# One attention's output bias row is issued ahead of an expert's weights instead of behind them

### Which function is being tuned?

```python
    x = x + _L0_xattn_ref(_layernorm(x, axis=-1), ctx_1024, ...)
    x = x + _L0_ffn_ref(_layernorm(x, axis=-1), ...)
    x = x + _L1_xattn_ref(_layernorm(x, axis=-1), ctx_1024, ctx_1024, mask_1x1xSxS2_ik0, ..., L1_xattn_bo)
    x = x + _L1_ffn_ref(_layernorm(x, axis=-1), L1_ffn_router_w, L1_ffn_up_w, L1_ffn_down_w)
    ...
def _L1_xattn_ref(q, k, v, mask, wq, bq, wk, bk, wv, bv, wo, bo):
    ...                                   # 16 heads of 16, 77 keys, softmax
    return ctx @ wo + bo                  # bo: the bias row of the change
```

### Which lines change?

The loads of the third region are `third` (the two weight transfers of network 4, an expert of the second layer), `b_bo` (the bias row, 1 KB) and `prefetch("c")` (the third layer's attention weights, 1 MB). The change issues `b_bo` first.

```diff
-            r.run([third, b_bo, prefetch("c"), xb, Part(sync=biases.sync), f1, exponentials_table(), f1_over,
+            r.run([b_bo, third, prefetch("c"), xb, Part(sync=biases.sync), f1, exponentials_table(), f1_over,
                    Part(sync=rest_of_third), xc, hidden, f2, Part(gpsimd=keep), exponentials_table(), f2_over,
                    Part(sync=rows_of_fourth), xd, f3, Part(sync=store)])
```

### What does the profiler show before the change?

The page is one execution under the profiler, slowest core; times in us unless marked ns, Lnnn a source line. Parts: engine busy times, 40 slices in busy tenths (PEclk is TensorE's granted clock), DMA queues, the critical chain, the costliest instruction groups (busy, mean ns, idle before and its releaser), DMA issues.

```text
span 580.1 us, 11906 instructions; the slowest of 8 cores (570.9 to 580.1 us)
## 1 busy us (share of the span) xinstructions
PE 547.1 (94%) x4570; PEld 449.9 (78%) x4570; DVE 390.3 (67%) x835; ACT 353.8 (61%) x768; POOL 125.5 (22%) x135
## 2 busy tenths in 40 slices
PE   7999899999999999799699999998989999999986
PEld 6777799986644444386478999997788999998774
DVE  4778646667899998005344788875765788775757
ACT  2465656742476777743325877765458888875560
POOL 0485455211000000003980000002992000000000
PEclk9999999999999999999669999999899999999998
DMA  7885100006940000009776165455044354400000
GB/s 207 230 238 173 47 1 2 2 9 193 282 146 2 2 1 2 1 1 278 237 176 197 24 225 190 146 182 173 28 147 146 114 177 146 146 2 1 1 2 18
DMA packets 44230, 62.31 MB, mean 107 GB/s; under 512 B 7727, under 2 KB 37260, under 8 KB 43982
## 3 DMA queue, kind: packets, MB, share of 16 engines
q1 hardware_dynamic: 44174, 61.56, 34.2%
HBM read 57.83 MB, written 5.03 MB: 108 GB/s over the span
## 4 chain that ended last, share of the span: by engine, by line
PE 39%; DVE 9%; DMA 2%; ACT 2%; issue 1%; SPq 1%; DVEq 0%
PE ps L1644 10%; PE ps L1646 10%; PE ps L1645 10%; PE ps L458 3%; PE ps L438 2%; DMA b_bo_rows<-in_b_bo 2%; SPq L2406 1%; PE ps L1357 1%; PE ps L195 1%; PE ps L415 1%; PE ps L1353 1%; DVE xc_k_diag L636 1%; DVE f_high L1918 0%; DVE f_low L1922 0%; DVE f_high L1913 0%
## 5 line engine op out<-in xcount | busy, mean ns | idle before, releaser
L1797 DVE TENSOR_TENSOR gated_hl<-ps,gated_hh 128x256 fp32r<-128x256 f32 x128 | 54.3, 424 | 53.1 <-ACT ps L1731 43.0
L2331 DVE TENSOR_REDUCE self_mp<-ps 128x1 f32<-128x512 f32 x128 | 81.3, 685 | 5.6 <-PE ps L2198 2.9
L2303 ACT ACTIVATE self_pr<-ps 128x1024 f32<-128x1024 f32 x64 | 65.4, 1025 | 26.2 <-PE ps L2264 26.2
L1644 PE MATMUL ps<-gated_w2h,gated_hh 128*128 128x256 f32 x256 | 72.9, 285 | 1.6 <-DVE gated_hl L1797 1.6
L1644 PE MATMUL ps<-gated_xh,gated_w1h 128*128 128x256 f32 x256 | 72.8, 284 | 0.6 <-DVE gated_xl L1787 0.4
L1645 PE MATMUL ps<-gated_w2l,gated_hh 128*128 128x256 f32 x256 | 72.4, 283 | 0.0
L1645 PE MATMUL ps<-gated_xl,gated_w1h 128*128 128x256 f32 x256 | 72.4, 283 | 0.0
L1646 PE MATMUL ps<-gated_w2h,gated_hl 128*128 128x256 f32 x256 | 72.4, 283 | 0.0
L1646 PE MATMUL ps<-gated_xh,gated_w1l 128*128 128x256 f32 x256 | 72.4, 283 | 0.0
L1644 PEld LDWEIGHTS ps<-gated_w2h,gated_hh 128*128 128x128 f32 x256 | 49.1, 192 | 2.2 <-DVE gated_hl L1797 2.0
L1644 PEld LDWEIGHTS ps<-gated_xh,gated_w1h 128*128 128x128 f32 x256 | 49.1, 192 | 1.2 <-DVE gated_xl L1787 0.8
(11 more groups left out here) (375 smaller groups left out, 1284.6 us busy)
## 6 DMA issues: line engine op xcount, KB each, us to landing
raw<-in_f_w SPq DMA_DIRECT2D x38, 1024.0 KB, 7.6
raw<-in_fa_w SPq DMA_DIRECT2D x2, 1024.0 KB, 14.1
self_kk<-self_keys SPq DMA_DIRECT2D x1, 2048.0 KB, 14.9
bias_table<-bias_by_offset SPq DMA_DIRECT2D x2, 616.0 KB, 10.1
x_tok<-in_x_rows SPq DMA_DIRECT2D x4, 256.0 KB, 6.0
square_a_sb<-in_square_a SPq DMA_DIRECT2D x1, 1024.0 KB, 9.3
rows_a<-in_rows_a SPq DMA_DIRECT2D x1, 1024.0 KB, 11.6
square_slots<-in_square_s SPq DMA_DIRECT2D x1, 1024.0 KB, 17.7
```

What stands on the lines that cost most here:

```text
L1644: pe.matmul(out, st_h, mv_h, start=first, stop=False, skip_group_check=True)
L1797: dve.tensor_tensor(hl[:, f % RING, :], full, hh[:, f % RING, :].bitcast(F32), ALU.subtract).then_inc(h_split, 1)
L2303: act.activation(pr[:, step // 2 % 2, :, heads[0]:heads[0] + 2, :].rearrange("p k h q -> p h k q"), m.ps[:, 2 * (step % 2):2 * (step % 2) ...
L2331: dve.tensor_reduce(mp[:, g % 2, i, j, half:half + 1], source, AX, ALU.max).then_inc(misc_free, 1)
```

### How fast was the old version?

| what | before |
| --- | --- |
| time, median of 3 (range) | 583.07 us (582.17 to 583.15) |
| profiled execution, its own time | 581.91 us |
| its span on the slowest core (core 3) | 580.1 us |
| spans of cores 0 to 7 | 576.4, 577.6, 570.9, 580.1, 577.7, 574.4, 575.3, 574.5 us |
| mean granted TensorE clock of cores 0 to 7 | 0.978, 0.979, 0.988, 0.974, 0.976, 0.985, 0.979, 0.991 |
| busy, TensorE matmul / VectorE / ScalarE / GpSimd | 94% / 67% / 61% / 22% |
| DMA of the bias row, share of the chain that ended last | 2% |

### Faster or slower?

New time over old: 0.9869, so faster.

| what | before | after |
| --- | --- | --- |
| time, median | 582.62 us (4 runs) | 575.28 us (4 runs, 574.5 to 577.33) |
| ratio, 95% interval | | 0.9869, 0.9848 to 0.9890 |
| profiled execution, its own time | 581.91 us | 575.40 us |
| span of its slowest core | 580.1 us (core 3) | 573.6 us (core 2) |
| spans, mean of the eight cores | 575.9 us | 570.6 us |

The forecast was 572.0 us, range 568.5 to 578.5. The first three runs of the kernel before had a median of 583.07 us, with the fourth it is 582.62. The program is the same on every engine but for the place of one DMA on SyncE. First the page after, the slowest core: busy TensorE, and the chain that ended last, in which the bias row's DMA (2% before) no longer appears.

What follows compares the result with a forecast made beforehand. The prediction took core 3, the slowest, to be held by TensorE's wait for the bias row and the low clock behind it: 4.6 + 7.1 + about 1, about 12.5 us; 11 us off 583.07 gave 572.0 us, range 568.5 to 578.5.

Steps and rivals of the forecast that it cites:

- The row should land about 276 us, narrowly early: Second layer's attention, core 3: 2 MB less ahead of the bias row saves about 7 us, against 4.6 us needed.
- 4.6 us of idle time, 7.1 us from the clock, about 1 us behind it: Core 3's gains: TensorE's wait for the row, half clock up to the projection, then projection and norm; together about 12.5 us.
- Most of this should reach the end: Expert network behind the attention: bound by TensorE, first two experts' weights split well ahead, so most of 12.5 us survives.
- Cores with a shorter wait have less to win and become the slowest: Core 4, 2.4 us shorter in the profile, idled only 1.7 us and should win about 9; hence 11 us off.
- the row might still wait behind what was queued before the barrier: Rival: 4 MB queued earlier keeps stall and low clock, expert's weights come later; about 585 us; slower by over 0.2%: 0.03.
- The middle case: Remaining TensorE idle time of 1 to 2 us before the bias product may keep the low clock: 578 to 580 us.

### Why was the prediction right in kind and its gain half again too large?

**The cause.** Forecast were 11 us less, measured 7.3 (582.62 to 575.28 us, ratio 0.9869). Before, TensorE stood still for a 1 KB bias row that was queued behind 2 MB of an expert's weights (1.6 to 5.8 us, 3.6 us in the mean of the cores), and then ran the rest of the attention wholly or partly at half clock, which cost another 4.2 us in the mean. With the row issued first both are gone on all eight cores, and the attention is 8.1 us shorter. Loading the row a region earlier, with the weights back in first place, took 575.0 us, ratio 0.9835 (0.9802 to 0.9867, against 0.9848 to 0.9890 with the change); so it is the row's arrival and not the weights' order.

**"The row should land about 276 us, narrowly early": right in effect.** No core waits for it. The trace shows no landing time for it, so the margin stays open. Priced were the bytes ahead of it (2 MB at 300 GB/s, 7 us); what the traces show is that SyncE also came to issue it late. On core 3 it did so 6.3 us behind the barrier before (271.41 against 265.10), as the issue of the first weight transfer alone took 4.4 us, and at once after (265.74 against 265.79). With the row behind one of the two transfers four of eight cores still waited 1.4 to 2.9 us, and on these it was issued 4.1 to 5.6 us behind the barrier; so on them both transfers had to be out of its way. The Trainium skill, DMA: Bandwidth & Descriptors, section "Queues, rings and completion order", says that each DMA engine consumes its descriptors in ring order, but that completion is not first in, first out per issuing engine. With one transfer less in front the idle time fell from 3.6 to 1.1 us in the mean of the cores, which fits the first half; no run here shows the second.

**"4.6 us of idle time, 7.1 us from the clock, about 1 us behind it": right on core 3.** It measured 4.6, 6.8 and 1.5 us, together 13.0 from the barrier to the expert network, for 12.5 forecast. That the clock is a cost of its own was shown with the row late as before and TensorE kept busy in the wait with 26 small matmuls: at 2.0 us more time up to the bias product the kernel took 579.1 us, ratio 0.9944, and bias product to projection 8.3 us instead of 12.7.

**"Most of this should reach the end": the first step that failed.** I took the expert network to be bound by TensorE and GpSimd's split of its first two experts (each fp32 weight into a high and a low part) to be well ahead. It was not, even in the trace of before: on core 3 it ended 3.0 us ahead of the network's first matmul, and on cores 2, 5, 6 and 7 1.1 to 3.0 us behind it. And the split does not move with the attention: on core 3 it ended at 303.4 us before and 302.9 after. The network, however, now starts at 294.1 instead of 306.4, in the midst of it. VectorE's routing steps then run beside GpSimd and take longer. VectorE's timeline, core 2 after the change, and then core 3 of a kernel in which GpSimd splits only a few columns of the second expert's weights; the same two operations:

```profile
304.71 1.35 DVE L2025 TENSOR_TENSOR r_gt<-r_gt,r_eq 128x128 f32<-128x128 f32 x1
306.83 1.08 DVE L2034 TENSOR_TENSOR r_g<-r_ex,r_rank 128x16 f32<-128x16 f32 x1
```

```profile
307.43 0.29 DVE L2032 TENSOR_TENSOR r_gt<-r_gt,r_eq 128x128 f32<-128x128 f32 x1
308.58 0.17 DVE L2041 TENSOR_TENSOR r_g<-r_ex,r_rank 128x16 f32<-128x16 f32 x1
```

GpSimd on core 2 at the same time; each of VectorE's two steps starts within 0.3 us behind one of these and ends within 0.2 us of its end (305.90 and 307.89):

```profile
304.61 1.29 POOL L1748 TENSOR_TENSOR gated_w2l<-raw,gated_w2h 128x512 fp32r<-128x512 f32 x1
...
306.61 1.28 POOL L1748 TENSOR_TENSOR gated_w2l<-raw,gated_w2h 128x512 fp32r<-128x512 f32 x1
```

TensorE, which needs gated_hl from VectorE behind them, waits for it 2.9 us in all on core 2 and 2.6 us on core 3, where it was 0.8 us on core 3 before. The traces of all seven kernels of this case, 56 cores, put it in order. From the network's first matmul it takes, in the median (range), to the third layer's attention and to the end:

| GpSimd's split ends, counted from the network's start | cores | the network alone, us | to the end, us |
| --- | --- | --- | --- |
| before it | 14 | 93.4 (93.3 to 93.8) | 272.4 (272.3 to 275.2) |
| 0 to 4 us behind it | 15 | 94.0 (93.9 to 95.9) | 273.1 (273.0 to 274.9) |
| 4 to 8 us behind it | 14 | 94.6 (94.0 to 94.6) | 273.5 (273.0 to 275.1) |
| 8 to 12 us behind it | 13 | 96.1 (95.6 to 96.2) | 275.2 (274.6 to 276.5) |

It is the split and not the early start: cores 6 and 5 of the changed kernel start the network at 293.6 and 293.4 us, their split ends 6.9 and 8.8 us behind that, and the network takes 94.6 and 95.7 us. So 1.7 us of the mean gain were given back in the network. Behind it the mean loses only 0.1 us more. But in the third layer's attention four cores, core 2 among them, fell to a lower clock and ran 1.4 us longer than the other four. Before it was two cores, and with the row loaded a region earlier one, so nothing ties this to the change. Core 2's row there, for work that takes 1.27 us at full clock:

```profile
399.77 2.35 PE L415 MATMUL ps<-xc_k_diag,xc_qT 128*128 128x308 f32 x4 [1.62 <-DVE xc_k_diag L636]
```

Core 0 gave back 2.8 us in the network; core 2 gave back 3.5 us in all, 2.2 in the network and 1.4 by that clock, and 0.1 came back later. The Trainium skill, SBUF — State Buffer, section "SBUF: two separate sides", says of the SBUF ports that VectorE and GpSimd share that whichever starts first "gets the pair for the whole instruction; the other fully blocks", among others for a VectorE operation with two SBUF inputs against a GpSimd operation that reads SBUF. The trace agrees: the two steps above read two SBUF tiles each and take 1.35 and 1.08 us instead of 0.29 and 0.17, while the subtraction that reads PSUM (gated_hl) keeps its 0.42 us.

**"Cores with a shorter wait have less to win and become the slowest", 11 us off the whole: the right mechanism, the wrong core and size.** I priced it by core 4, 9 us (its wait was 1.61 us, not 1.7). Core 4's attention did gain 9.4 us, but it entered 2.4 us later and gave back 1.3 us behind, so its span fell by 5.7. Core 2, whose clock had been low for only a short time (bias product to projection 9.8 us), had just 4.0 us to win; 3.2 us of later entry and 3.5 us behind the attention made it the last, at 573.6 us. From one profile I had treated a core's place in the order as fixed. It is not: in four runs of the changed kernel the slowest core was 2, 0, 6 and 2. Entries to the attention spread from 263.3 to 268.1 us in the changed kernel. Their mean was 1.0 us later than in the profile of before (265.0 us), though nothing ahead of that barrier is changed; with the loads in the old order and only matmuls added behind the barrier it was 266.2 and 266.8 us, so the new order is not needed to explain it.

How much of the 11 us is missing is itself uncertain: the interval of the change's ratio stands for 6.4 to 8.9 us, and that of the run with the row loaded a region earlier for 7.8 to 11.6 us. That the time fell well inside the range owes something to its width: the loss in the network and the spread of entries were not in the sum.

**The rivals.** That the row might still wait behind what was queued before the barrier, with 585 us, did not happen. The middle case, a rest of idle time that costs the clock (578 to 580 us against 583), did, in the run with one transfer still in front: 581.4 us, ratio 0.9940. But a rest of 1.4 us kept its clock there (core 2), and 2.4 to 2.9 us lost it.

### What carries over to other kernels?

A small operand that many instructions of an in-order engine wait behind goes to the head of the DMA queue, or a stage earlier; price the wait together with the clock of what follows it, core by core, and expect the slowest core's loss to set the time. Where the wait can't be removed, dummy matmuls in it win back the clock, but the whole gains only once no core is left with a wait that costs it the clock: with 20 matmuls two cores still lost it, one of them for nearly 15 us, and the time stayed (ratio 0.9991); with 26 none did (0.9944). And ask which work on a neighbouring engine keeps its own schedule when a stage moves forward: what was finished before may now run beside it.

### What did the runs show of the hardware?

- The length of a wait does not tell what the clock costs behind it. Bias product to projection takes 8.3 to 8.6 us at full clock (up to 9.9 us on a few cores that paused once more within it); behind waits of 1.61 and 1.66 us it took 15.0 and 14.9 us, behind 5.76 us only 10.5, and behind 1.38 and 1.59 us it kept its 8.5 and 8.3. Core 7 before the change, 5.8 us idle, then half clock (1.2 GHz), then full (2.4 GHz), with TensorE busy in both (columns: stretch, its us, busy us of TensorE, its weight loads, VectorE, ScalarE and GpSimd, granted clock, DMA share, GB/s):

```profile
278.40:284.20 5.80, 0.04 (x2) 0.02 (x1) 3.19 (x5) 0.92 (x2) 5.56 (x6) 0.83 1.03 354
284.20:289.10 4.90, 4.90 (x42) 3.47 (x42) 0.00 (x0) 1.70 (x4) 4.71 (x6) 0.50 0.38 104
289.10:294.70 5.60, 5.60 (x118) 4.50 (x114) 2.06 (x5) 3.16 (x8) 5.39 (x6) 1.00 0.68 118
```

- Four GpSimd memsets of 128x2048, 1.8 us each and one behind the other, held up a VectorE operation of 0.21 us for 6.77 us. It reads a single SBUF tile; it was not let in between them.
